# x added to the turned graph product by GpSimd, its bias by a 52nd row of the product

### Which function is being tuned?

```python
xm  = x.mean(axis=2)
inp = rw[i] @ x + rb[i]                                    # per subset, 256 x 128 x 17
m   = tanh((c1w[i] @ xm + c1b[i])[:, :, None] - (c2w[i] @ xm + c2b[i])[:, None, :])
Af  = (c3w[i] @ m + c3b[i]) * alpha + A[i]                 # per channel, 17 x 17
y   = sum over i of einsum('ncuv,nctv->nctu', Af, inp)     # the graph product
y   = relu(gbn_s * y + gbn_b + x)
h_k = relu(br_s1[k] * (br_w1[k] @ y + br_b1[k]) + br_bb1[k])   # k = 0, 1: then a convolution over t
...                                                        # a branch with max-pool over t, a plain one
out = relu(concat(branches) + x)
```

### What was edited?

The graph product gets a 52nd row a half. In `inpT` that row is filled with ones (one of the 13 padding rows, which were all zeros), and in the topology it holds gbn_b of the channel; it comes from one more row of c3 (gbn_b) against one more row of `tanh_blocks` (a one in the 52nd column). So the product that leaves PSUM has the bias in it. `add_x` moves from VectorE to GpSimd: one tensor_tensor over both halves of the channels in place of two scalar_tensor_tensor, at the same unit numbers. On GpSimd it stands before `h_low` of the same unit and behind `x_low` and `x_sum`.

```diff
-KP = HB + KA
-KM = SUB * REL + SUB + 1
+KC = KA + 1
+KP = HB + KC
+KM = SUB * REL + SUB + 2
...
@@ GpSimd
+            def add_x(m, k, buf):
+                pool.wait_ge(y_turned, m * NK + k + 1)
+                rows = z[k % 2][:, :, :, 0:V]
+                nc.gpsimd.tensor_tensor(rows, rows, buf[:, :, chunk_cols(k)].rearrange("c b (t u) -> c b t u", u=V),
+                                        ALU.add).then_inc(z_ready, 1)
...
-                    for s, m, _ in graph_slots(q, n, r, head, tail):
+                    for s, m, rm in graph_slots(q, n, r, head, tail):
+                        if s in ADD_AT:
+                            add_x(m, ADD_AT[s], xb[rm])
                         if s in HL_AT:
                             h_low(m, HL_AT[s])
@@ ScalarE, tanh
-                    dst = bass.AP(mbd, rows.offset + i, [rows.ap[0], [KA, V], [SUB, V]])
+                    dst = bass.AP(mbd, rows.offset + i, [rows.ap[0], [KC, V], [SUB, V]])
@@ VectorE
+            nc.vector.memset(yT[:, 0, 0:T // QW, :], 1.0).then_inc(fill_set, 1)
...
-            def add_x(m, k, buf):
-                dve.wait_ge(y_turned, m * NK + k + 1)
-                for cb in range(CB):
-                    rows = z[k % 2][:, cb, :, 0:V]
-                    ins = nc.vector.scalar_tensor_tensor(
-                        rows, rows, vec[:, V_GB + cb:V_GB + cb + 1],
-                        buf[:, cb, chunk_cols(k)].rearrange("c (t u) -> c t u", u=V), ALU.add, ALU.add)
-                ins.then_inc(z_ready, 1)
...
-                        if s in ADD_AT:
-                            add_x(m, ADD_AT[s], xb[rm])
@@ TensorE
-                        ins = nc.tensor.matmul(ps_tr[j % 2][HB * c:HB * c + KA, uu * P:(uu + 1) * P],
-                                               mbd[:, u * KA:(u + 1) * KA], c3T[:, c * P:(c + 1) * P],
+                        ins = nc.tensor.matmul(ps_tr[j % 2][HB * c:HB * c + KC, uu * P:(uu + 1) * P],
+                                               mbd[:, u * KC:(u + 1) * KC], c3T[:, c * P:(c + 1) * P],
...
-                                                   top[HB * cb:HB * cb + KA, :, QW * g + 4 * e + i],
-                                                   inpT[HB * cb:HB * cb + KA, slot, 4 * g + i, :],
+                                                   top[HB * cb:HB * cb + KC, :, QW * g + 4 * e + i],
+                                                   inpT[HB * cb:HB * cb + KC, slot, 4 * g + i, :],
```

More of the change, by code:

```diff
@@ L102, in some @@
     return not isinstance(count, int) or count > 0
-V_GS, V_GB, V_RB, V_S1, V_B1, V_BB1, V_B2, V_BB2 = 0, 2, 4, 10, 11, 12, 13, 14
-V_SM, V_BM, V_BBM, V_SO, V_BO, V_BBO, V_C1, V_C2, V_AL, V_S2 = 15, 16, 17, 18, 19, 20, 21, 22, 23, 24
-NV = 25
+V_GS, V_RB, V_S1, V_B1, V_BB1, V_B2, V_BB2 = 0, 2, 8, 9, 10, 11, 12
+V_SM, V_BM, V_BBM, V_SO, V_BO, V_BBO, V_C1, V_C2, V_AL, V_S2 = 13, 14, 15, 16, 17, 18, 19, 20, 21, 22
+NV = 23
 D_IN, D_H, D_A, D_M, D_B, D_D = 0, 6, 7, 8, 9, 10
@@ L149, in build @@
         w2l = sb("w2_low", [P, BR * SHIFTS, P], F32R)
-        mbd = sb("tanh_blocks", [KM, V * KA])
+        mbd = sb("tanh_blocks", [KM, V * KC])
         c3T = sb("c3T", [KM, CB * P])
@@ L176, in build @@
         blocks_cleared = sem("blocks_cleared")
-        zeros_set = sem("zeros_set")
+        fill_set = sem("fill_set")
         rows_loaded = sem("rows_loaded")
-        zero_rows = sem("zero_rows")
+        fill_rows = sem("fill_rows")
         setup_step = sem("setup_step")
@@ L353, in _ @@
             sp.wait_ge(blocks_cleared, 1)
-            for lo, hi, src in ((SUB * REL, KM - 1, ind), (KM - 1, KM, atop)):
+            for lo, hi, src in ((SUB * REL, KM - 2, ind), (KM - 2, KM, atop)):
                 rows = mbd[lo:hi, :]
-                dst = bass.AP(mbd, rows.offset, [rows.ap[0], [KA, V], [1, KA]])
+                dst = bass.AP(mbd, rows.offset, [rows.ap[0], [KC, V], [1, KC]])
                 sp.dma_start(dst, src).then_inc(rows_loaded, 16)
@@ L359, in _ @@
             load(2, 2)
-            zeros = yT[:, :, :, :].rearrange("p b t i -> p (b t i)")[:, 0:(HB - KA) * T].rearrange("p (k t) -> p k t", t=T)
-            sp.wait_ge(zeros_set, 1)
+            fill = yT[:, :, :, :].rearrange("p b t i -> p (b t i)")[:, 0:(HB - KA) * T].rearrange("p (k t) -> p k t", t=T)
+            sp.wait_ge(fill_set, 2)
             for r in range(NX):
@@ L366, in _ @@
                     sp.dma_start(iscr[r, rows, :, :].rearrange("k c t -> c k t"),
-                                 zeros[:, 0:HB - KA, :]).then_inc(zero_rows, 16)
-            sp.wait_ge(zero_rows, 16 * NX * CB)
+                                 fill[:, 0:HB - KA, :]).then_inc(fill_rows, 16)
+            sp.wait_ge(fill_rows, 16 * NX * CB)
             sp.wait_ge(setup_done, 1)
@@ L543, in _ @@
             nc.vector.memset(mbd[:, :], 0.0).then_inc(blocks_cleared, 1)
-            nc.vector.memset(yT[:, :, :, :], 0.0).then_inc(zeros_set, 1)
+            nc.vector.memset(yT[:, :, :, :], 0.0).then_inc(fill_set, 1)
+            dve.wait_ge(fill_set, 1)
+            nc.vector.memset(yT[:, 0, 0:T // QW, :], 1.0).then_inc(fill_set, 1)
             nc.vector.memset(hh[:, :, :].bitcast(F32), 0.0)
@@ L582, in _ @@
             high_low(w2h[:, :, :].rearrange("p a b -> p (a b)"), w2l[:, :, :].rearrange("p a b -> p (a b)"), st_w2)
-            nc.vector.tensor_scalar(c3T[0:KM - 1, :], c3T[0:KM - 1, :], vec[0:KM - 1, V_AL:V_AL + 1], None, ALU.mult)
+            nc.vector.tensor_scalar(c3T[0:KM - 2, :], c3T[0:KM - 2, :], vec[0:KM - 2, V_AL:V_AL + 1], None, ALU.mult)
             def fused_bias(dst, s, b, bb):
@@ L868 @@
     c12 = np.concatenate([a["g_c1w"].reshape(SUB * REL, C), a["g_c2w"].reshape(SUB * REL, C)], 0).T
-    c3 = np.concatenate([a["g_c3w"].transpose(0, 2, 1).reshape(SUB * REL, C), a["g_c3b"], np.ones((1, C), f)], 0)
-    atop = np.ascontiguousarray(a["A"].transpose(1, 2, 0)).reshape(1, V, KA)
-    ind = np.ascontiguousarray(np.broadcast_to(np.tile(np.eye(SUB, dtype=f), (1, V))[:, None, :], (SUB, V, KA)))
+    c3 = np.concatenate([a["g_c3w"].transpose(0, 2, 1).reshape(SUB * REL, C), a["g_c3b"], np.ones((1, C), f), a["gbn_b"].reshape(1, C)], 0)
+    atop = np.zeros((2, V, KC), f)
+    atop[0, :, 0:KA] = a["A"].transpose(1, 2, 0).reshape(V, KA)
+    atop[1, :, KA] = 1
+    ind = np.zeros((SUB, V, KC), f)
+    ind[:, :, 0:KA] = np.tile(np.eye(SUB, dtype=f), (1, V))[:, None, :]
     vecs = np.zeros((P, NV), f)
     vecs[:, V_GS:V_GS + 2] = a["gbn_s"].reshape(CB, P).T
-    vecs[:, V_GB:V_GB + 2] = a["gbn_b"].reshape(CB, P).T
     vecs[:, V_RB:V_RB + 6] = a["g_rb"].reshape(SUB, CB, P).transpose(2, 1, 0).reshape(P, BLK)
```

### What did one profiled run look like?

The page is one execution under the profiler, slowest core; times in us unless marked ns, Lnnn a source line. Parts: engine busy times, 40 slices in busy tenths (PEclk is TensorE's granted clock), DMA queues, the critical chain, the costliest instruction groups (busy, mean ns, idle before and its releaser), DMA issues.

```text
span 4023.0 us, 114014 instructions
## 1 busy us (share of the span) xinstructions
PE 3683.4 (92%) x45792; PEld 3345.7 (83%) x45792; DVE 3066.7 (76%) x5020; ACT 2567.3 (64%) x4657; POOL 1463.7 (36%) x1012
## 2 busy tenths in 40 slices
PE   6999999899999999899989999999989999899996
PEld 5888888888888888888888888888878888888885
DVE  3677777777877777787787787777777777787787
ACT  3566666666666666666666666666666666666664
POOL 3433333334333343333333343333333433333330
PEclk9999999999999999999999999999999999999998
DMA  7787788777886788777877788778877778677873
GB/s 249 230 254 220 236 249 253 231 239 235 251 254 216 235 247 253 225 244 242 251 241 231 232 252 252 218 237 251 252 229 241 236 238 258 207 240 245 252 222 122
DMA packets 903284, 952.64 MB, mean 237 GB/s; under 512 B 19534, under 2 KB 656434, under 8 KB 890422
## 3 DMA queue, kind: packets, MB, share of 16 engines
q1 hardware_dynamic: 902710, 944.71, 75.4%
HBM read 511.70 MB, written 432.93 MB: 235 GB/s over the span
## 4 chain that ended last, share of the span: by engine, by line
issue 63%; POOL 24%; PE 9%; DVE 3%; ACT 1%; POOLq 1%; DMA 1%; DVEq 0%; SPq 0%; ACTq 0%
POOL x_sum L392 13%; POOL x_low L379 7%; POOL h_low L397 4%; PE ps_inp L737 2%; PE ps_inp L738 1%; PE ps_inp L739 1%; PE ps_tr L788 1%; DVE z L643 1%; PE ps_tr L773 1%; DMA inpT<-inp_by_row 1%; PE ps_c L737 0%; DVE z L651 0%; PE ps_c L738 0%; PE ps_c L739 0%; PE ps_m L737 0%
## 5 line engine op out<-in xcount | busy, mean ns | idle before, releaser
L737 PE MATMUL ps_inp<-x_high,rw_high 128*128 128x384 f32 (+1 forms) x3456 | 1221.0, 353 | 275.9 <-POOL x_low L379 248.8
L379 POOL TENSOR_TENSOR x_low<-x,x_high 128x768 fp32r<-128x768 f32 (+1 forms) x288 | 625.9, 2173 | 1806.3 <-ACT x_high L425 1806.3
L738 PE MATMUL ps_inp<-x_low,rw_high 128*128 128x384 f32 (+1 forms) x3456 | 1158.2, 335 | 0.0
L739 PE MATMUL ps_inp<-x_high,rw_low 128*128 128x384 f32 (+1 forms) x3456 | 1156.5, 335 | 0.0
L434 ACT ACTIVATE inp<-ps_inp,derived 128x384 f32<-128x384 f32 (+1 forms) x1104 | 612.0, 559 | 740.4 <-PE ps_inp L739 735.5
L737 PEld LDWEIGHTS ps_inp<-x_high,rw_high 128*128 128x128 f32 x3456 | 671.1, 194 | 368.6 <-issue 291.5
L738 PEld LDWEIGHTS ps_inp<-x_low,rw_high 128*128 128x128 f32 x3456 | 673.9, 195 | 0.0
L739 PEld LDWEIGHTS ps_inp<-x_high,rw_low 128*128 128x128 f32 x3456 | 670.3, 194 | 0.0
L479 ACT ACTIVATE h<-ps_h,derived 64x136 f32<-64x136 f32 x1536 | 565.3, 368 | 158.4 <-PE ps_h L739 142.1
L617 DVE TENSOR_SCALAR inp<-ps_inp,derived 128x384 f32<-128x384 f32 (+1 forms) x624 | 370.7, 594 | 256.0 <-PE ps_inp L739 245.6
L631 DVE COPY yT<-ps_tr 113x512 f32<-113x512 f32 x384 | 264.2, 688 | 375.3 <-PE ps_tr L788 373.8
(11 more groups left out here) (60 smaller groups left out, 5880.2 us busy)
## 6 DMA issues: line engine op xcount, KB each, us to landing
inpT<-inp_by_row SPq DMA_DIRECT2D x384, 1024.0 KB, 8.3
inp_by_row<-inp SPq DMA_DIRECT2D x480, 576.0 KB, 4.8
x<-in_x SPq DMA_DIRECT2D x96, 1088.0 KB, 8.0
out<-x SPq DMA_DIRECT2D x96, 748.0 KB, 5.8
inp_by_row<-inp SPq DMA_DIRECT2D x96, 384.0 KB, 4.2
out<-x SPq DMA_DIRECT2D x48, 680.0 KB, 5.8
inp_by_row<-yT SPq DMA_DIRECT2D x6, 832.0 KB, 8.6
inpT<-in_rw SPq DMA_DIRECT2D x1, 768.0 KB, 4.0
```

The source lines that it names most:

```text
L379: nc.gpsimd.tensor_tensor(chunk(xl[k % 2], k), by_joint(r, k), chunk(xh[k % 2], k).bitcast(F32), ALU.subtract).then_inc(xl_ready, 1)
L737: nc.tensor.matmul(out, w[0], a[0], start=first, stop=False)
L738: nc.tensor.matmul(out, w[0], a[1], start=False, stop=False)
L739: return nc.tensor.matmul(out, w[1], a[0], start=False, stop=last)
```

### What were the times without the change?

| | before |
|---|---|
| median of 3 runs | 4025.15 us |
| the profiled execution, its own time | 4024.8 us |
| its span in the trace | 4023.0 us |
| mean granted TensorE clock | 0.961 of full |
| TensorE matmul busy | 3683.4 us (92%) |
| VectorE busy | 3066.7 us (76%) |
| ScalarE busy | 2567.3 us (64%) |
| GpSimd busy | 1463.7 us (36%) |

### Faster or slower?

Change in run time: +0.40%.

| | before | after |
|---|---|---|
| median, first set of runs | 4020.9 us (8 runs) | 4035.6 us (8 runs) |
| median, a second set | 4019.2 us (23 runs) | 4028.9 us (11 runs) |
| span of the profiled execution | 4023.0 us | 4034.5 us |
| mean granted TensorE clock, second set | 0.961 | 0.966 |

The kernel became slower: the ratio is 1.0040 (95% interval 1.0029 to 1.0051) in the first set and 1.0025 (1.0015 to 1.0035) in the second, so 10 to 15 us.

What follows compares the result with a forecast made beforehand. TensorE bounds the kernel, with one large wait a sample for x_low that a chain of small steps ends. Two later sums add 1.1 us a sample, 48 times, 53 us: 4078 us predicted, within 4030 to 4115.

Steps and rivals of the forecast that it cites:

- What bounds the kernel, and where the change acts: TensorE, busy 3683 of 4023 us; the sum lies on the chain ending its x_low wait, 48 times, 248.8 us.
- How much later the sums come: Sums of pieces 0 and 1, before x_high: each 0.45 to 0.85 us later on GpSimd; 1.1 us a sample taken.
- That the chain's length goes into the time in full, 48 times: TensorE's wait for the next sample's x_low: 1.1 us longer a sample, 48 times, 53 us added to the time.
- The sums that leave VectorE give nothing back: VectorE: the 768 sums moved off it save no time, since its sums elsewhere in the step have slack.
- The 52nd row: Graph product on TensorE: the added row brings no matmul and no column that streams.
- The way to the other side: VectorE starts turns and y_low earlier, the wait shrinks 0.5 us a sample: 4001 us; faster by over 0.3%: chance 0.13.

### Why the direction was right and the size was not

The change made the kernel 10 to 15 us slower (4028.9 and 4035.6 us in two sets of runs, against 4019.2 and 4020.9). The main cause is that GpSimd's sum of x to z takes 1.27 us where VectorE's two took 0.92, and that two of the eight sums of a sample lie on the path on which TensorE waits. With the sums of pieces 0 and 1 alone on GpSimd, and all else as in the kernel that has only the 52nd row, the time went from 4014.5 to 4026.7 us. With those two on VectorE and the other six on GpSimd it was 4011.1 us, with no loss at all.

**What bounds the kernel, and where the change acts: right.** The prediction took TensorE's one large wait a sample, for x_low, as the place, and the chain turn, sum, y_high, y_low, second turn and sum, y_high, hidden activation, x_high, x_low as what ends it. One more GpSimd instruction of 0.99 us ahead of the sum of piece 1 raised the wait for x_low from 256.7 to 299.3 us and the time by 42 to 49 us.

**How much later the sums come: too high, and this step failed.** The prediction added 0.45 to 0.85 us for each of two sums and took 1.1 us a sample. It was 0.64 us, from 12.45 to 13.09 us between the turn of piece 0 and TensorE's restart, in the sample where it restarts at 2027.01 us before and at 2035.80 after. Two things were off. The sum was sized by x_sum, another GpSimd sum of the same shape, at 1.38 to 1.76 us. The sum of piece 0 takes 1.27 us, those of pieces 1 and 2 together 2.48, so each of the two came about 0.39 us later: 0.35 in its own length and 0.04 in the steps from and to the other engines. And VectorE, free of the sums, gave 0.15 us back, where the prediction had 0.1: the first sum's 0.39 us of delay had shrunk to 0.24 when y_low of piece 0 started. 48 times 0.64 us is 31 us, where the prediction had 53.

x_sum was a poor model for a sum at a quieter place: it took between 1.35 and 2.06 us for one and the same shape, so its average of 1.76 us has waiting in it.

The Trainium skill, GPSIMD Engine Reference, section 3.1, gives about 2.6 cycles an element for a two-input tensor_tensor on GpSimd, and 1.96 times VectorE's time for an add of 2048 elements. An estimate by the first, at that page's 1.2 GHz, is 1.18 us for 544 elements, near the measured 1.27. Against VectorE the ratio here is only 1.4, 1.27 us to the 0.92 us of its two instructions.

**That the chain's length goes into the time in full, 48 times: failed.** The prediction multiplied its 1.1 us a sample by 48 and took nothing off. The 31 us of longer chain became 10 to 15 us of time. In the sample above all of the 0.64 us stood in TensorE's waits, so what came back did so in other parts of the step. The traces show three places; no run takes one of them alone, so they are read and not shown:

- TensorE loses less to its lower clock, 1.2 GHz, at which it runs for a while after the restart. In the sample above that was 4.7 us of its work before and 4.0 us after. Over the whole trace the time at the lower clock in which TensorE was busy, counted half since the clock is half, adds up to 116.3 us before and 108.1 after, 8 of the 31 us. The busy time of its matmuls doesn't show this gain (3683.4 to 3686.0 us), so 8 us is an estimate; see the last section.
- Some of TensorE's other waits shrank, in the profiled execution from 43.2 us to 31.7 (for DMA, for VectorE's reading of the plain branch, and those that nothing in the profile ends). The changed kernel profiled a second time had 24.4 us of them, so they also differ by 7 us from one execution to the next.
- x_high has a second floor, the load of x, and a longer chain costs nothing in a sample that waits for it. Before, x_high waited for the load in 5 samples, 2.5 us in all, and after in one, so this is worth a few us at most: the mean from turn to restart grew by 0.56 us where the median grew by 0.64. It counts for more where the chain is shortest: in the kernel with the bias row and every sum on VectorE x_high waited in 12 samples, and from there to the one with pieces 0 and 1 on GpSimd the median grows by 0.81 us and the mean by 0.60, so that 10 of 39 us were hidden.

Not every lengthening comes back. The next 0.94 us, by the instruction inserted ahead of the sum of piece 1, arrived in full: 45 us of chain, 42 to 49 us of time. Why the first 0.64 us cost so much less than the next 0.94 stays open.

**"The sums that leave VectorE give nothing back": within the scatter.** With the early sums on VectorE, moving the other six to GpSimd took 3.4 us off (4014.5 to 4011.1); with the early sums on GpSimd it added 2.2 us (4026.7 to 4028.9, in another set). The 95% intervals of the two ratios to before overlap both times.

**The 52nd row: no cost, as predicted, and a gain for sums that stay on VectorE.** It lets the sum drop the per-partition bias. With the row and the sums on VectorE the instruction took 438 ns where it had taken 497, the time from turn to restart was 12.28 us in place of 12.46, and the kernel took 4014.5 us against 4020.1. The changed kernel has no sum on VectorE and keeps none of this gain. So the price of the two early sums on GpSimd is 12.2 us against the kernel with the row and every sum on VectorE (4014.5 to 4026.7), and 6.6 us against the kernel before.

**The way to the other side,** VectorE starting the turns so much earlier that the wait shrinks, fell: in the same sample the turn of piece 0 stands where it stood against the work ahead of it, y_low then waits 0.25 us for y_high, and the emptier queue of VectorE was worth 0.15 us.

### What carries over to other kernels?

Where an engine waits once a round for a chain of small steps on other engines, a step's latency is the price, not its engine's load: moving it to an idle but slower engine lengthens the round. Split such a move by position and move only what lies off the chain; here that was pieces 2 to 7, and the kernel took 4011.1 us in place of 4020.1, of which the bias row alone gave 5.6 us. Size a moved instruction by its shortest occurrences, and count which samples are already held by something else, since in those a longer chain is free. A part of a change that only enables the rest, as the bias row, can be worth timing alone.

### What did the runs show of the hardware?

**A constant is cheaper than a per-partition scalar** in VectorE's scalar_tensor_tensor of 128x272 float32 with a strided output: 438 ns with 0.0, 497 ns with a column of `vec`.

**VectorE's y_low is held up by GpSimd's x_low.** In the timeline after, y_low takes 0.72 us in one place and 1.88 us where x_low (from 2033.49 us, 2.18 us long) runs on GpSimd; it ends 0.58 us after x_low does, a little less than the 0.72 us that it takes alone.

```profile
2034.37 1.88 DVE L662 SCALAR_TENSOR_TENSOR y_low<-z,y_high 128x544 fp32r<-128x544 f32 x1 [2.09 <-ACT y_high L477]
```

This trace agrees with the Trainium skill, SBUF — State Buffer, section "Who interferes with whom": a VectorE instruction with two SBUF inputs and a GpSimd one that reads SBUF exclude each other, and the later one stands still. The average of y_low was 840 ns before, 953 after, and 982 with the bias row and no sum on GpSimd at all. That last kernel was 5.6 us faster than the one before, so a longer average of y_low does not by itself cost time here, and no run shows it to have had a part in the loss.

**The lower clock after a wait follows the waits' length and place unevenly.** These are two stretches of the trace before, the wait and the 8.2 us behind it (columns: stretch, its length, busy time of PE, PEld, DVE, ACT and POOL, granted clock, DMA share, GB/s):

```profile
2022.50:2027.01 4.51, 0.01 (x2) 0.01 (x1) 3.19 (x6) 3.02 (x5) 2.31 (x2) 0.76 0.71 214
2027.01:2035.20 8.19, 8.19 (x47) 7.75 (x48) 4.54 (x9) 4.53 (x8) 0.97 (x1) 0.71 0.01 2
```

And the two of after:

```profile
2031.06:2035.80 4.74, 0.00 (x0) 0.00 (x1) 2.62 (x5) 3.24 (x6) 2.31 (x2) 0.70 0.71 211
2035.80:2044.00 8.20, 8.20 (x50) 7.77 (x51) 3.60 (x7) 4.85 (x9) 2.28 (x3) 0.75 0.01 2
```

The granted clock falls to half, 1.2 GHz, during the wait, in which TensorE does nothing, and rises again some microseconds into the work: it is low from 2024.9 to 2031.7 us before and from 2033.0 to 2039.8 us after. After the change more of the low level lies in the wait (0.70 against 0.76), where it costs nothing, and less in the work (0.75 against 0.71). Over all runs the mean granted clock was 0.960 and 0.959 with both early sums on VectorE and the row in place, and between 0.9646 and 0.9655 in the three kernels of the same sets that have them on GpSimd (0.964 in the first set of the changed kernel); with the wait lengthened by a further 0.89 us it was 0.958. By a straight line through the runs of one kernel, a run that was granted 0.001 more was between 0.7 and 2.3 us shorter, depending on the kernel; by that, as an estimate, a difference of 0.004 goes with some 3 to 9 us. What sets how much of it falls on work is open: a longer wait was followed by less low clock in one step and not in the next.
